# Six unused products of constants ahead of every forward transform in the second inverse transform

## The chip, the cores and the metric

The kernel runs on one core of a Trainium2 chip. The metric is the device time of one execution in microseconds (us); the time before is the median of three runs. The engines are TensorE (PE, with its weight loads PEld), VectorE (DVE), ScalarE (ACT), GpSimd (POOL) and SyncE (SP), which issues DMAs.

## What is computed

The program has two layers on an input of 4 x 32 images of 128 x 128. The first is an operator layer: a spectral attention over the 32 images of a batch, then two mixing layers with a Fourier convolution each. The second is an attention over tokens and a mixture of experts. The change lies between the two mixing layers of the first:

```python
attn = fno_layer(attn, proj_w, proj_skip_w, proj_skip_b, (H, W))
attn = instance_norm(attn + tokens, attn_norm_g, attn_norm_b)
m = instance_norm(attn, norm2_g, norm2_b)
m = fno_layer(m, mixer_w1, mixer_skip_w1, mixer_skip_b1, (H, W), norm=(mixer_norm_g1, mixer_norm_b1), act=_gelu)
m = fno_layer(m, mixer_w2, mixer_skip_w2, mixer_skip_b2, (H, W), norm=(mixer_norm_g2, mixer_norm_b2))
out = instance_norm(m, mixer_out_g, mixer_out_b) + attn
```

`fno_layer` keeps the lowest 34 x 17 modes of a Fourier transform, multiplies them with weights, transforms back, and adds a scaled copy of its input.

## The kernel before

The stages stand in `build`, one after the other. `stage_inverse` is called three times, with `kind` 'proj', 'mix1' and 'mix2'; each call transforms the modes of all 128 images back into pixels. The change concerns the second call, `mix1`, which also does the gelu and the first half of the next layer's forward transform.

The images are in `images_b`, one row of pixels per partition. `image_sets` cuts them into 33 sets of at most four images: a quad `q` is 12 images (the last one 8), and its three sets `j` = 0, 1, 2 take every third image of it. For each set `b` the engines do this:

- TensorE: `first(q)` once a quad, 12 products with 128 columns (L1207 to L1209); `second(b)`, three products with 512 columns that give the pixels of the set in one of four PSUM banks (L1220 to L1222); `forward(b)`, one float32 product per image with 34 columns (L1230), which the profile shows as two records each. Its bank is number 6 or 7 in turn, of which it fills 4 x 34 columns.
- DVE: `linear(b + 1)` (L1340), `combine(b)` (L1382), which adds the pixels to the linear part, `gelu_statistics(b - 1)` (L1356), `halved(b - 3)` (L1364), and once a quad `half(q + 2)` (L1325).
- ACT: the gelu of set `b` (L1307), `affine(b)`, four activations (L1281), `copied(b - 2)` (L1272), and once a quad `half(q + 2)` (L1264).
- POOL: an addition and a copy per set (L1186, L1189).
- SP: loads the input images and the next weights at the start of the stage (L1173).

Each engine takes its instructions in the order written; between engines semaphores count. The loop of TensorE is `second(b)`, `forward(b - 2)` and, after the third set of a quad, `first(q + 2)`. `forward(b)` waits for the gelu of its set (`ready`) and for `halved` of set `b - 2`, which reads the same bank. ACT's gelu of set `b` waits for `combine(b)` and, from the third set on, for `forward(b - 2)`. ACT's `half` waits for TensorE's `first`, DVE's `half` for ACT's.

`rows_high` is a constant table of three blocks of 128 columns in 16 bits, filled at the program's start.

Of the kernel before, what the change touches and what calls it, by code (L numbers as in the profile page):

```python
# [1080 lines left out]
            for q in range(QUADS) for j in range(3)]  # L1081

def stage_inverse(nc, held, m, kind, mix=None, ins=None):

# [11 lines left out]
    def width(b):  # L1098
        return len(sets[b][2])
# [4 lines left out]
    def turned(r):  # L1104
        n = len(COEF_BANKS[r])
        return m.ps[2 + r % 6][0:FM, 0:n * P].rearrange("p (t x) -> p t x", x=n)
# [47 lines left out]
    with nc.Block() as block:  # L1154
        @block.sync
        def _(sp):
            if kind == 'proj':
                mix_img = mix.rearrange("t h w -> h t w")
                for q in range(QUADS):
                    if q >= 4:  # L1160
                        sp.wait_ge(s.used, 3 * (q - 3))
                    t = slice(12 * q, min(NI, 12 * q + 12))
                    sp.dma_start(m.b[:, t, :], mix_img[:, t, :]).then_inc(arrived[q % 4], 16)
                    if q == 3:
                        sp.wait_ge(s.cleared, 1)
                        load_mixer(sp, m, ins, 1, s.weights)
            if kind == 'mix1':
                x_img = ins['x'].rearrange("b t h w -> h (b t) w")
                for q in range(QUADS):
                    t = slice(12 * q, min(NI, 12 * q + 12))  # L1170
                    if q >= 4:
                        sp.wait_ge(arrived[q % 4], 16 * (q // 4))
                    sp.dma_start(m.a[:, t, :], x_img[:, t, :]).then_inc(arrived[q % 4], 16)  # L1173
                load_mixer(sp, m, ins, 2, s.weights)
                sp.wait_ge(s.weights, 32)
# [19 lines left out]
        @block.tensor  # L1195
        def _(pe):
            def first(q):
                if q == 0:
                    pe.wait_ge(s.high, len(COEF_BANKS))
                    pe.wait_ge(s.low, len(COEF_BANKS))  # L1200
                if q >= 2:
                    pe.wait_ge(s.blow, q - 1)
                for i, g in enumerate(range(4 * q, min(4 * q + 4, TRIPLES))):
                    n = min(3, NI - 3 * g)
                    part = m.ps[q % 2][0:n * FM, i * NW:i * NW + NW]
                    ch, cl = (c[:, 3 * g:3 * g + n, :].rearrange("p t x -> p (t x)") for c in (m.coefH, m.coefL))
                    pe.matmul(part, ch, m.colsH, start=True, stop=False)  # L1207
                    pe.matmul(part, ch, m.colsL, start=False, stop=False)
                    mm = pe.matmul(part, cl, m.colsH, start=False, stop=True)  # L1209
                mm.then_inc(s.first, 1)  # L1210

            def second(b):
                q, j, gs = sets[b]
                if j == 0:
                    pe.wait_ge(s.blow, q + 1)
                if b >= 4:
                    pe.wait_ge(s.used, b - 3)
                out = m.ps[2 + b % 4][:, 0:len(gs) * NW]
                part = slice(0, len(gs) * NW)
                pe.matmul(out, m.rowsH[:, j, :], m.halfH[:, q % 2, part], start=True, stop=False)  # L1220
                pe.matmul(out, m.rowsL[:, j, :], m.halfH[:, q % 2, part], start=False, stop=False)
                pe.matmul(out, m.rowsH[:, j, :], m.halfL[:, q % 2, part], start=False, stop=True).then_inc(s.rows, 1)  # L1222

            def forward(b):

                pe.wait_ge(s.ready, b + 1)
                if b >= 2:
                    pe.wait_ge(s.halved, b - 1)
                for i in range(width(b)):
                    mm = pe.matmul(m.ps[6 + b % 2][:, i * FM:i * FM + FM], m.ust[:, b % 2, i, :], m.dft17,  # L1230
                                   start=True, stop=True)
                mm.then_inc(s.forward, 1)

            if kind == 'proj':
                pe.wait_ge(s.sized, 1)
                pe.matmul(m.ps[0][:, 0:1], m.unity, m.col[:, 24:25], start=True, stop=True).then_inc(s.total, 1)
            for r, xs in enumerate(COEF_BANKS):
                if r >= 6:
                    pe.wait_ge(s.high, r - 5)
                    pe.wait_ge(s.low, r - 5)  # L1240
                for i, xf in enumerate(xs):
                    mm = pe.transpose(turned(r)[:, :, i], m.coef[:, xf, :], m.ident)
                mm.then_inc(s.turned, 1)
            first(0)
            first(1)
            for b in range(len(sets)):
                second(b)
                if kind == 'mix1' and b >= 2:
                    forward(b - 2)
                q, j, _ = sets[b]  # L1250
                if j == 2 and q + 2 < QUADS:
                    first(q + 2)
            if kind == 'mix1':
                forward(len(sets) - 2)
                forward(len(sets) - 1)
# [1484 lines left out]
def build(nc, ins, const, where, out, upto=99):  # L2740
    with ExitStack() as ctx:
        mix = nc.dram_tensor("mixed_scratch", (NI, NH, NW), F32, kind="Internal").ap()
        spill = nc.dram_tensor("normed_scratch", (2, NI * P, D), F16, kind="Internal").ap()
        m = memory(nc, ctx, where)
        held, ffn = [], []
        stages = [
            lambda: stage_tokens(nc, held, m, ins, const),
            lambda: stage_modes(nc, held, m),
            lambda: stage_scores(nc, held, m),
            lambda: stage_mix(nc, held, m, mix),  # L2750
            lambda: stage_inverse(nc, held, m, 'proj', mix=mix, ins=ins),
            lambda: stage_factors(nc, held, m),
            lambda: stage_inverse(nc, held, m, 'mix1', ins=ins),
            lambda: stage_mixer(nc, held, m),
            lambda: stage_inverse(nc, held, m, 'mix2'),
            lambda: stage_maps(nc, held, m, ins),
            lambda: stage_attention(nc, held, m, ins, spill, ffn[0]),
            lambda: stage_ffn(nc, held, m, out, spill, ffn[0]),
        ]
        for i, stage in enumerate(stages[:upto]):  # L2760
            if i == 6:
                nc.clear_and_free_semaphores(held)
                held.clear()
                nc.all_engine_barrier()
                ffn.append(ffn_semaphores(nc, held))
            stage()
# [27 lines left out]
```

## Time and profile before

| | us |
|---|---|
| median of three runs | 2229.76 |
| lowest and highest of them | 2220.68, 2231.22 |
| the profiled execution | 2228.9 |
| its span, first to last instruction | 2226.9 |
| second inverse transform, from its first product to its last | 319.6 to 445.2 |

The whole span has PE busy 2006.6 us (90%), DVE 1875.4 us (84%), ACT 1619.5 us (73%) and POOL 694.7 us (31%). These are averages over stages that have different limits; the stage of the change takes 126 us of the 2227.
### The profile page before, as it was taken

Reading aid. Unit: us, or ns where it says so; the run is one execution under the profiler, and the core shown is the slowest. Engines: PE = TensorE matmul, PEld = TensorE weight load, DVE = VectorE, ACT = ScalarE, POOL = GpSimd, SP = SyncE. Lnnn points to the kernel's source line nnn. Section 1 sums busy time; section 2 is a strip of 40 time slices with the busy share of each in tenths; the row PEclk is TensorE's granted clock in tenths of the full one; section 3 lists DMA queues with packets and bytes.
Section 4 is the critical chain, followed back from the end, with each engine's and each line's share of the span. In section 5 each row is a group of like instructions: output and inputs, shape, how many; then the busy total and the mean of one; then the engine's idle time right before and its main releaser. Section 6 shows DMA issues by size and latency. Waiting matters only on the chain. (4 is left out here: it accounts for less than half of the span.)

```text
span 2226.9 us, 30049 instructions
## 1 busy us (share of the span) xinstructions
PE 2006.6 (90%) x10118; PEld 1023.2 (46%) x10118; DVE 1875.4 (84%) x3484; ACT 1619.5 (73%) x2293; POOL 694.7 (31%) x670
## 2 busy tenths in 40 slices
PE   8765858956799999999999999999999999998878
PEld 7723426633344444444444444444444444433333
DVE  4767888878778888898999888999988998898887
ACT  1445226656588888889888888888887888876777
POOL 1026404524702012021342120442200231216878
PEclk9977655555799999999999999999999999999999
DMA  9003642000100000000100000001010010004211
GB/s 314 17 21 146 161 117 51 1 1 6 28 2 20 1 10 1 10 10 1 25 20 15 10 7 4 19 16 24 10 24 15 6 25 10 6 15 91 72 39 48
DMA packets 171583, 78.99 MB, mean 35 GB/s; under 512 B 101268, under 2 KB 169108, under 8 KB 169893
## 3 DMA queue, kind: packets, MB, share of 16 engines
q1 hardware_dynamic: 166036, 75.57, 13.1%
q10 hardware_dynamic: 5392, 1.51, 0.3%
q8 instruction: 80, 1.31, 0.2%
q14 instruction: 75, 0.61, 0.1%
HBM read 36.91 MB, written 24.12 MB: 27 GB/s over the span
## 5 line engine op out<-in xcount | busy, mean ns | idle before, releaser
L2064 ACT ACTIVATE inner<-banks,key_bias,scales 128x1024 f32<-128x1024 f32 x512 | 616.2, 1204 | 181.9 <-PE banks L1908 175.3
L2242 DVE TENSOR_TENSOR weights_low<-weights,weights_high 128x1024 f16<-128x1024 f32 x512 | 700.0, 1367 | 17.1
L2071 ACT ACTIVATE weights<-inner 128x1024 f32<-128x1024 f32 x512 | 541.1, 1057 | 43.1 <-DVE weights_low L2242 28.0
L2238 DVE CAST weights_high<-weights 128x1024 f16<-128x1024 f32 x512 | 395.6, 773 | 124.1 <-ACT weights L2071 105.0
L1908 PE MATMUL banks<-queries_high,keys_high 128*128 128x512 f16 x1024 | 305.5, 380 | 5.0 <-ACT inner L2064 4.5
L1923 PE MATMUL banks<-weights_high,tokens_high 128*128 128x512 f16 x1024 | 304.6, 379 | 1.8 <-DVE weights_high L2238 1.6
L1908 PE MATMUL banks<-queries_low,keys_high 128*128 128x512 f16 x1024 | 305.5, 380 | 0.0
L1923 PE MATMUL banks<-weights_low,tokens_high 128*128 128x512 f16 x1024 | 304.5, 379 | 1.1 <-DVE weights_low L2242 1.1
L1908 PE MATMUL banks<-queries_high,keys_low 128*128 128x512 f16 x1024 | 305.2, 380 | 0.0
L1923 PE MATMUL banks<-weights_high,tokens_low 128*128 128x512 f16 x1024 | 304.6, 379 | 0.0
L2336 POOL CAST sums_high<-sums 128x512 f16<-128x512 f32 x30 | 35.9, 1196 | 709.9 <-ACT sums L2054 692.0
L2613 ACT ACTIVATE scaled<-banks,gates 128x128 f32<-128x128 f32 x512 | 146.8, 373 | 59.1 <-PE banks L2572 58.8
L1923 PEld LDWEIGHTS banks<-weights_high,tokens_high 128*128 128x128 f16 x1024 | 99.6, 98 | 124.0 <-DVE weights_high L2238 3.8
L1908 PEld LDWEIGHTS banks<-queries_low,keys_high 128*128 128x128 f16 x1024 | 100.4, 98 | 121.5 <-issue 1.1
L1923 PEld LDWEIGHTS banks<-weights_low,tokens_high 128*128 128x128 f16 x1024 | 99.5, 98 | 123.5 <-DVE weights_low L2242 5.1
L1908 PEld LDWEIGHTS banks<-queries_high,keys_low 128*128 128x128 f16 x1024 | 100.4, 98 | 121.4 <-issue 1.1
L1923 PEld LDWEIGHTS banks<-weights_high,tokens_low 128*128 128x128 f16 x1024 | 100.2, 98 | 120.9
L1908 PEld LDWEIGHTS banks<-queries_high,keys_high 128*128 128x128 f16 x1024 | 97.8, 98 | 103.0 <-ACT inner L2064 7.5
L2570 PE MATMUL banks<-expert_weights_high,normed_high 128*128 128x512 f16 x256 | 97.9, 383 | 26.9 <-DVE residual_and_scaled L2673 23.7
L2673 DVE SCALAR_TENSOR_TENSOR residual_and_scaled<-banks,gates,residual_and_scaled 128x128 f32<-128x128 f32 x384 | 110.0, 342 | 0.1
L2720 POOL TENSOR_TENSOR scaled_halves<-scaled 128x512 f32<-128x512 f32 x64 | 82.0, 1281 | 71.9 <-ACT scaled L2613 71.0
L2572 PE MATMUL banks<-expert_weights_high,normed_low 128*128 128x512 f16 x256 | 98.1, 383 | 0.0
(643 smaller groups left out, 3119.8 us busy)
## 6 DMA issues: line engine op xcount, KB each, us to landing
images_b<-in_x SPq DMA_DIRECT2D x32, 256.0 KB, 9.2
images_a<-in_x SPq DMA_DIRECT2D x8, 1024.0 KB, 9.9
mixed_scratch<-images_a SPq DMA_DIRECT2D x4, 2048.0 KB, 14.0
result<-group_result SPq DMA_DIRECT2D x32, 256.0 KB, 2.3
images_b<-mixed_scratch SPq DMA_DIRECT2D x10, 768.0 KB, 4.9
images_a<-in_x SPq DMA_DIRECT2D x10, 768.0 KB, 9.3
normed_scratch<-maps_and_expert_weights SPq DMA_DIRECT2D x56, 128.0 KB, 2.1
mixer_weights<-in_L_conv_mixer_w SPq DMA_DIRECT2D x4, 272.0 KB, 6.3
```

Of the source, the lines that this page charges most:

```text
L1908: mm = pe.matmul(m.ps[2 * (t % 2) + h], key[:, par, part], query[:, q, 512 * h:512 * h + 512], start=(i == 0), stop=(i == 2))
L1923: mm = pe.matmul(m.ps[4 + h], value[:, par, k, :], weight[:, t % DEEP, 512 * h:512 * h + 512], start=(k == 0 and i == 0), stop=(k == KT - ...
L2064: act.activation(m.inner[:, t % 2, :], m.pair[t % 2], ACT.Exp, scale=m.fs[:, 1:2], bias=m.kb[:, c // QN % 2, k:k + 1]).then_inc(s.inner, 1)
L2071: act.activation(m.wt[:, t % 2, :], m.inner[:, t % 2, :], ACT.Exp).then_inc(s.outer, 1)
L2238: vec.tensor_copy(m.wH[:, t % DEEP, :], m.wt[:, t % 2, :]).then_inc(s.high, 1)
L2242: vec.tensor_tensor(m.wL[:, t % DEEP, :], m.wt[:, t % 2, :], m.wH[:, t % DEEP, :], ALU.subtract)\
L2336: after(pool.tensor_copy(m.oH[:, part], m.oS[:, part]))
L2570: pe.matmul(bank, m.lnH[:, t % RING, j, :], m.w8H[:, cols], start=True, stop=False)
L2572: pe.matmul(bank, m.lnL[:, t % RING, j, :], m.w8H[:, cols], start=False, stop=True)\
L2613: o = act.activation(m.pb[:, n % 4, e, :], m.ps[ABANK[n % 2]][:, e * D:e * D + D], ACT.Copy, scale=m.gate[:, n, 4 + e:5 + e])
L2673: vec.scalar_tensor_tensor(out=m.u[:, n % 8, :], in0=m.ps[DBANK[n % 3]][:, e * D:e * D + D], scalar=m.gate[:, n, e:e + 1], in1=acc, op0=AL ...
L2720: pool.tensor_tensor(m.half[:, i % 2], m.pb[:, slot:slot + 2, 0:2], m.pb[:, slot:slot + 2, 2:4], ALU.add)\
```

## The change

Every `forward(b)` of the stage issues six more products, after its waits and before its own products. They multiply two blocks of `rows_high` (256 columns) by the first block and write columns 256 to 511 of the bank of the set, which nobody reads. Result and order of everything else are as before.

```diff
+FILL = 6
+
+
 def stage_inverse(nc, held, m, kind, mix=None, ins=None):
...
                 pe.wait_ge(s.ready, b + 1)
                 if b >= 2:
                     pe.wait_ge(s.halved, b - 1)
+                for _ in range(FILL):
+                    pe.matmul(m.ps[6 + b % 2][:, 256:512], m.rowsH[:, 0, :], m.rowsH[:, 1:3, :], start=True, stop=True)
                 for i in range(width(b)):
                     mm = pe.matmul(m.ps[6 + b % 2][:, i * FM:i * FM + FM], m.ust[:, b % 2, i, :], m.dft17,
                                    start=True, stop=True)
```

On TensorE, around two sets in the middle of the stage, the program before has this row of instructions (names: `banks` PSUM, `table` the transform's constants, `row_stats_and_image_stage` the gelu's output, which rows of the trace shorten to `ow_stats_and_image_stage`):

```order
L1220 MATMUL banks<-half_inverse_high,rows_high 128x512
L1221 MATMUL banks<-half_inverse_high,rows_low 128x512
L1222 MATMUL banks<-half_inverse_low,rows_high 128x512
L1230 MATMUL banks<-table,row_stats_and_image_stage 128x34 x4
L1207 MATMUL banks<-cols_high,spare 102x128
```

And after the change, with line numbers three or five higher:

```order
L1223 MATMUL banks<-half_inverse_high,rows_high 128x512
L1224 MATMUL banks<-half_inverse_high,rows_low 128x512
L1225 MATMUL banks<-half_inverse_low,rows_high 128x512
L1233 MATMUL banks<-rows_high 128x256 x6
L1235 MATMUL banks<-table,row_stats_and_image_stage 128x34 x4
L1210 MATMUL banks<-cols_high,spare 102x128
```

The six products stand between the second step of one set and the forward transform of another; nothing else on TensorE, and nothing on the other engines, has another place.

## Rows read from the trace of the kernel before

**Rows 1.** Stretches: busy time of each engine (instructions), then granted clock, DMA.

```profile
core 0: us, PE busy (x) PEld busy (x) DVE busy (x) ACT busy (x) POOL busy (x), PEclk, DMA share, GB/s
319.60:326.20 6.60, 6.46 (x33) 3.68 (x33) 3.94 (x11) 2.46 (x3) 0.00 (x0) 0.51 1.21 290
327.00:330.00 3.00, 2.93 (x27) 2.36 (x27) 2.95 (x11) 2.69 (x8) 1.27 (x1) 0.99 1.20 291
338.50:384.30 45.80, 41.59 (x180) 30.85 (x180) 37.31 (x125) 29.95 (x77) 22.57 (x24) 0.50 0.16 34
...
395.79:445.20 49.41, 45.31 (x192) 34.58 (x192) 40.65 (x138) 33.68 (x90) 26.71 (x30) 0.50 0.00 1
350.00:360.00 10.00, 9.99 (x45) 7.69 (x45) 7.88 (x26) 6.39 (x17) 5.65 (x6) 0.50 0.00 0
...
500.00:520.00 20.00, 19.90 (x81) 9.38 (x80) 19.55 (x64) 20.00 (x53) 14.97 (x12) 0.50 0.01 1
```

**Rows 2.** TensorE in order of time, one quad.

```profile
start us, us, engine line op out<-in xcount [idle before <-releaser]
384.34 1.89 PE L1230 MATMUL banks<-table,ow_stats_and_image_stage 128*128 128x34 f32 x8 [1.05 <-DVE features L1364]
386.04 0.62 PE L1220 MATMUL banks<-half_inverse_high,rows_high 102*128 102x512 f16 x1
...
386.88 0.63 PE L1222 MATMUL banks<-half_inverse_low,rows_high 102*128 102x512 f16 x1
387.30 1.76 PE L1230 MATMUL banks<-table,ow_stats_and_image_stage 128*128 128x34 f32 x8
388.99 0.34 PE L1207 MATMUL banks<-cols_high,spare 34*102 34x128 f16 x1
...
390.44 0.61 PE L1220 MATMUL banks<-half_inverse_high,rows_high 102*128 102x512 f16 x1
...
391.69 1.76 PE L1230 MATMUL banks<-table,ow_stats_and_image_stage 128*128 128x34 f32 x8
393.26 0.62 PE L1220 MATMUL banks<-half_inverse_high,rows_high 102*128 102x512 f16 x1
...
394.10 0.63 PE L1222 MATMUL banks<-half_inverse_low,rows_high 102*128 102x512 f16 x1
395.79 1.04 PE L1230 MATMUL banks<-table,ow_stats_and_image_stage 128*128 128x34 f32 x4 [1.05 <-DVE features L1364]
```

**Rows 3.** TensorE's waits, 338.5 to 446 us.

```profile
engine line waited for: us in total, times, longest us
PE banks L1230 <- DVE features L1364: 14.8, 9, 6.1
...
PE banks L1230 <- ACT ow_stats_and_image_stage L1307: 0.5, 1, 0.5
```

**Rows 4.** ACT and DVE in the same quad, in order of time.

```profile
388.28 0.74 DVE L1382 SCALAR_TENSOR_TENSOR modes<-banks,small,modes 128x512 f32<-128x512 f32 x1
...
389.15 0.63 ACT L1307 ACTIVATE ow_stats_and_image_stage<-modes 128x512 f32<-128x512 f32 x1 [0.49 <-DVE modes L1382]
...
391.39 0.57 ACT L1264 CAST half_inverse_high<-banks 102x512 f16<-102x512 f32 x1
...
391.99 0.69 DVE L1325 TENSOR_TENSOR half_inverse_low<-banks,half_inverse_high 102x512 f16<-102x512 f32 x1 [2.00 <-ACT half_inverse_high L1264]
...
395.36 0.28 DVE L1364 SCALAR_TENSOR_TENSOR features<-banks,features 128x136 f16<-128x136 f32 x1
```

**Rows 5.** TensorE in order of time, the last set of the stage.

```profile
440.08 0.41 PE L1220 MATMUL banks<-half_inverse_high,rows_high 102*128 102x256 f16 x1
440.28 0.42 PE L1221 MATMUL banks<-half_inverse_high,rows_low 102*128 102x256 f16 x1
440.50 0.42 PE L1222 MATMUL banks<-half_inverse_low,rows_high 102*128 102x256 f16 x1
```

**Rows 6.** TensorE in order of time, where the clock was granted in full.

```profile
327.07 1.08 PE L1230 MATMUL banks<-table,ow_stats_and_image_stage 128*128 128x34 f32 x8 [0.63 <-ACT ow_stats_and_image_stage L1307]
328.08 0.26 PE L1207 MATMUL banks<-cols_high,spare 34*102 34x128 f16 x1
...
328.88 0.39 PE L1220 MATMUL banks<-half_inverse_high,rows_high 102*128 102x512 f16 x1
...
329.55 1.59 PE L1230 MATMUL banks<-table,ow_stats_and_image_stage 128*128 128x34 f32 x8
```

## The prediction

> **What bounds the kernel now.** I read three things in this order: the stretches of the second inverse transform with their granted clock, then one period of it on TensorE, then what ACT and DVE do in that same period.
>
> The stretches [rows 1] show that the stage runs at half clock. From 338.5 us to 445.2 us the granted clock is 0.50 throughout, which is the 1.2 GHz level; only a short piece near its start (327 to 330 us) was granted 0.99. TensorE is shown busy 41.59 us of 45.80 and 45.31 us of 49.41, so it has little room, but it does have some.
>
> The period is one quad of images, which is three sets. On TensorE [rows 2] it goes from the forward transform that starts at 384.34 us to the one at 395.79 us: 11.45 us. The wait in it returns eight times with like length [rows 3]. In it stand three forward transforms (L1230), three second steps (L1220 to L1222) and one first step (L1207 to L1209). Start to start, where nothing is waited for, a second step takes 387.30 - 386.04 = 1.26 us and 391.69 - 390.44 = 1.25 us, a forward transform 386.04 - 384.34 = 1.70, 388.99 - 387.30 = 1.69 and 393.26 - 391.69 = 1.57 us, and the first step 390.44 - 388.99 = 1.45 us. The third second step starts its last product at 394.10 us; with the 0.42 us that one product of 512 columns takes (386.88 to 387.30), TensorE is out of work at 394.52 us and stands until 395.79 us, 1.27 us. The profile calls it 1.05 us, because its bars contain the drain of the last product. So a period is 10.18 us of work and 1.27 us of waiting, and it is always the same wait: for `halved` (DVE L1364).
>
> The list of waits [rows 3] gives the whole stage: that wait occurs 9 times, 14.8 us in all, the longest 6.1 us. The long one is at the start of the stage, ahead of 338.56 us. The other eight make 8.7 us by the bars, about 8 x 1.27 = 10.2 us by the starts; another 0.5 us stands before the last set.
>
> ACT and DVE [rows 4] show why TensorE waits and why the stage takes 11.45 us a quad. In the third set of a quad ACT does the gelu at 389.15 us, four affines, a copy, and only then the half at 391.39 us; DVE has waited 2.00 us for that half when it starts at 391.99 us, and everything behind it, up to `halved` at 395.36 us, is late by as much. That chain closes the period, and TensorE is a short step behind it.
>
> **The change part by part.** It removes nothing and moves nothing between engines. It adds 33 x 6 = 198 products of 256 columns to TensorE, in `forward`, after its two waits and ahead of its own products. No semaphore is added. The written columns 256 to 511 of the bank are read by nobody, since a forward transform fills 4 x 34 = 136 columns; so DVE, ACT, POOL and the DMA queues issue what they did before.
>
> The price of one product: the only products of 256 columns in this stage are those of the last set [rows 5]; they start at 440.08, 440.28 and 440.50 us, 0.20 to 0.22 us apart, at the half clock. Half of the 0.42 us of 512 columns is 0.21 us too. All six have the same stationary operand, which in the rows is loaded beside the running product and costs nothing of its own. I take 6 x 0.213 = 1.28 us a set at half clock. At full clock [rows 6] three products of 512 columns and the load before the next step take 329.55 - 328.88 = 0.67 us, so six of 256, the same number of columns, take about 0.65 us.
>
> What of it is on the path: at half clock a period has 10.18 + 3 x 1.28 = 14.02 us of TensorE work, against 11.45 us. The 1.27 us of waiting are swallowed, then TensorE sets the period. Do the others keep up with 14.0 us? The closest chain: the gelu of the third set also waits for the forward transform of two sets before, which stands right behind the new products. It ends at 388.99 us now and at 390.27 us then, so that gelu goes from 389.15 to about 390.47 us, 1.32 us later, and so do the half, DVE's half and `halved`, whose reader could then start at 395.79 + 1.32 = 397.11 us. TensorE itself arrives at the same place after two more sets of products, at 394.52 + 2 x 1.28 = 397.08 us. Both agree within 0.03 us, so the period becomes 14.0 to 14.1 us by either count: 2.6 us more per quad.
>
> The sum for the stage: the products of the first two sets run before 338.56 us, in a place where TensorE waits 6.1 us anyway, and cost nothing. The other 31 sets bring 31 x 1.28 = 39.7 us (the three narrow sets at the end have six products as well). From this go the waits that they fill, 10.2 + 0.5 = 10.7 us. That leaves **+29.0 us** if the clock stays at half.
>
> What the clock does. The change makes TensorE's stream denser, and the stage's start shows that a dense stretch can raise the clock: from 319.60 to 326.20 us the engine ran first and second steps almost without a gap (6.46 us busy), and 327 to 330 us was granted 0.99 [rows 1]. In the changed kernel the longest run without a forward transform in it is first step, second step, six products: 1.45 + 1.25 + 1.28 = 4.0 us, once a quad; the others are 2.5 us. Against a lasting rise stands the third inverse transform: from 500 to 520 us TensorE is busy 19.90 us of 20.00 with products of 512 columns and is granted 0.50 all the same [rows 1]. So I expect a rise once or twice in nine quads, for about the 3 us that one lasted here; each gives back at most what it lasts. I take -3 us, between 0 and -10.
>
> The Trainium skill, page "TensorE: Matmul & The Clock Gate", section "What's actually happening", says that the half clock is the default and that activity lifts it. By that rule alone the added products would bring the stage to full clock and the time would be that of the first rival. This trace bears it out only in part: from 350 to 360 us the engine is shown busy 9.99 us of 10.00 at a granted 0.50 [rows 1].
>
> The sum against the profiled execution: 2226.9 us of span and 2.0 us around it, 2228.9 us, which lies 0.9 us under the median of 2229.76. 2228.9 + 29.0 - 3 = 2254.9, so **2255 us**.
>
> **The rivals.**
>
> *The clock rises and stays.* This one ends on the other side. Its place is the forward transform of each set, its price the same six products at full clock. A forward transform then takes 328.08 - 327.07 = 1.01 us, a second step 0.67, the first step 328.88 - 328.08 = 0.80 [rows 6]: a period has 3 x (1.01 + 0.67 + 0.65) + 0.80 = 7.8 us of TensorE work, under 11.45 us, and everything is hidden. Little is won, because the chain through ACT's half does not contain TensorE at full speed: the third gelu of the quad waits for DVE's L1382, which ends at 388.28 + 0.74 = 389.02 us, as much as for the forward transform, whose bar ends at 387.30 + 1.76 = 389.06 us [rows 2, 4]. That is under 0.1 us a quad, and about 1 us in the last forward transforms, which stand alone. 2228.9 - 2 = 2227 us. It decides once more than about nine tenths of the stage run at 1.0. For it: the 0.99 after the dense start. Against it: 500 to 520 us, and that at full clock TensorE would wait for 3.6 us of every 11.45, where the 3 us at 0.99 ended with 2.93 us busy out of 3.00.
>
> *The clock rises in about half of the stage.* Half of 29 us: 2243 us.
>
> *ACT and DVE fall behind as well.* The two counts above were equal within 0.03 us; if each of the three delayed gelus of a quad adds to the chain, not only the third, it grows by up to another 1.28 us a quad, 9 x 1.28 = 11.5 us: 2255 + 11 = 2266 us. Against it: in the first two sets of a quad DVE still has work in hand.
>
> *The products do not bite.* They would be free if TensorE's wait covered them: that needs 3.84 us a quad, and it has 1.27. Two products a set would be covered, six are not. Or they run faster than their columns; the starts in [rows 5] give no ground for it. 2229 us.
>
> **How the numbers follow.** Half clock with short rises, 2246 to 2262 us: 0.74. Clock risen nearly throughout, 2224 to 2231 us: 0.10. Half of the stage, 2236 to 2246 us: 0.07. A longer chain on ACT and DVE, 2262 to 2270 us: 0.06. No bite: 0.03. The range is 2240 to 2264 us and leaves out the first rival, the products without bite, the lower edge of the half case and the upper part of the longer chain, together about 0.2. A measurement of this kernel can tell about 0.5%, 11 us, from no change. Faster by more than that: 0.02, only by luck with the clock in the later stages. Within it: 0.14, from the risen clock, the products without bite and the edge of the half case. Slower: 0.84.
>
> **What would show it.** The new line's 198 products at half clock start 0.21 us apart; a quad takes 14.0 us between the same two forward transforms; TensorE's wait for L1364 is nearly gone; the granted clock from 340 us to the stage's end is 0.50, apart from one to three pieces of some 3 us; the stage ends some 26 us later, and the stages behind it keep their lengths. It is wrong if the clock in that stretch is granted near 1.0 (then the time is near 2227 us), or if the quads come to 14.0 us but `halved` or the gelu is again what TensorE waits for.

## The result, and the profile after

The changed kernel takes 2252.95 us (median of 4 runs, 2249.91 to 2255.36); the kernel before takes 2228.4 us (median of 4, 2220.68 to 2231.22). The ratio is 1.0117, with a 95% interval from 1.0098 to 1.0137: 1.2% slower, 24.6 us. Forecast were 2255 us and a range of 2240 to 2264.

The profiled execution has a span of 2248.1 us, 21.2 us more than before. The stage itself, from its first product to the first product of the next stage, takes 152.5 us (314.83 to 467.34 us) against 126.3 us (319.61 to 445.92 us), 26.2 us more. The code ahead of the stage, which is the same in both, was 4.8 us shorter in this execution, and what follows took 1780.8 us against 1781.0. So all that the change costs lies in the stage.

Line numbers are three higher from `stage_inverse` on and five higher behind the new lines: L1233 are the new products, L1235 the forward transform, L1369 `halved`, L1312 the gelu, L1269 and L1330 the halves on ACT and DVE.

The stretches after the change (columns as in [rows 1]); the second one answers to the two long ones there:

```profile
core 0: us, PE busy (x) PEld busy (x) DVE busy (x) ACT busy (x) POOL busy (x), PEclk, DMA share, GB/s
315.60:467.30 151.70, 148.53 (x672) 108.59 (x670) 97.91 (x334) 81.88 (x207) 60.51 (x66) 0.50 0.19 45
333.20:467.30 134.10, 133.16 (x603) 99.09 (x603) 84.45 (x294) 71.24 (x185) 54.87 (x60) 0.50 0.06 13
500.00:520.00 20.00, 18.97 (x92) 9.44 (x93) 14.57 (x43) 18.74 (x48) 12.56 (x10) 0.58 0.00 1
```

The granted clock is 0.50 from 315.6 us to the end of the stage. From the third set on TensorE has no idle time left to speak of: 133.16 us busy of 134.10. The last line is again a piece of the third inverse transform, an earlier one than before, as that stage starts 21 us later here; it has 0.58.

TensorE in order of time, one quad after the change; it answers to [rows 2]:

```profile
start us, us, engine line op out<-in xcount [idle before <-releaser]
...
394.19 1.76 PE L1235 MATMUL banks<-table,ow_stats_and_image_stage 128*128 128x34 f32 x8
395.88 0.34 PE L1210 MATMUL banks<-cols_high,spare 34*102 34x128 f16 x1
...
397.33 0.61 PE L1223 MATMUL banks<-half_inverse_high,rows_high 102*128 102x512 f16 x1
...
398.16 0.63 PE L1225 MATMUL banks<-half_inverse_low,rows_high 102*128 102x512 f16 x1
398.58 1.49 PE L1233 MATMUL banks<-rows_high 102*128 102x256 f16 x6
399.87 1.76 PE L1235 MATMUL banks<-table,ow_stats_and_image_stage 128*128 128x34 f32 x8
401.43 0.62 PE L1223 MATMUL banks<-half_inverse_high,rows_high 102*128 102x512 f16 x1
...
402.27 0.63 PE L1225 MATMUL banks<-half_inverse_low,rows_high 102*128 102x512 f16 x1
402.70 1.49 PE L1233 MATMUL banks<-rows_high 102*128 102x256 f16 x6
403.98 1.76 PE L1235 MATMUL banks<-table,ow_stats_and_image_stage 128*128 128x34 f32 x8
405.55 0.62 PE L1223 MATMUL banks<-half_inverse_high,rows_high 102*128 102x512 f16 x1
...
406.81 1.49 PE L1233 MATMUL banks<-rows_high 102*128 102x256 f16 x6
408.09 1.12 PE L1235 MATMUL banks<-table,ow_stats_and_image_stage 128*128 128x34 f32 x5
```

From one forward transform to the same one a quad later it is 408.09 - 394.19 = 13.90 us. The six new products take 399.87 - 398.58 = 1.29 us and 403.98 - 402.70 = 1.28 us. The wait is gone: where it stood, behind the third second step, the last product starts at 402.27 us, and the next block follows 0.43 us later (before it was 1.69 us, 394.10 to 395.79). The forward transform in that place takes 405.55 - 403.98 = 1.57 us; before, the one behind the wait took 1.70.

The group of the new products, and TensorE's waits from 333 us to the end of the stage, answering to [rows 3]:

```profile
L1233 PE MATMUL banks<-rows_high 102*128 102x256 f16 x198 | 48.9, 420 | 2.2 <-DVE features L1369 1.5 <-ACT ow_stats_and_image_stage L1312 0.6
```

```profile
PE banks L1233 <- DVE features L1369: 1.5, 1, 1.5
```

Of 14.8 us in 9 waits one of 1.5 us is left, at the start of the stage. ACT and DVE in the quad shown, answering to [rows 4]:

```profile
396.04 0.63 ACT L1312 ACTIVATE ow_stats_and_image_stage<-modes 128x512 f32<-128x512 f32 x1 [1.78 <-issue]
...
398.28 0.57 ACT L1269 CAST half_inverse_high<-banks 102x512 f16<-102x512 f32 x1
...
398.88 0.69 DVE L1330 TENSOR_TENSOR half_inverse_low<-banks,half_inverse_high 102x512 f16<-102x512 f32 x1 [3.53 <-ACT half_inverse_high L1269]
...
402.24 0.28 DVE L1369 SCALAR_TENSOR_TENSOR features<-banks,features 128x136 f16<-128x136 f32 x1
```

The gelu of the third set waits for nothing that the profile shows beside its row; it starts when the forward transform's bar ends (394.19 + 1.76 = 395.95 us). DVE now waits 3.53 us for ACT's half, not 2.00. `halved` ends at 402.52 us, and its reader, the products at 402.70 us, starts as soon as TensorE is through with the second step. Before, `halved` ended at 395.64 and its reader started 0.15 us later; so here the two come together almost to the tenth.

### The profile page after: what moved, and what is told of

The parts are those of the page before. It is cut to its first block and busy times, and to the rows that moved or that the text cites. A ratio compares the mean times of both kernels' runs of the same rounds, so it can differ in the third digit from the quotient of the medians.

```text
span 2248.1 us, 30445 instructions
## 1 busy us (share of the span) xinstructions
PE 2038.0 (91%) x10316; PEld 1047.6 (47%) x10316; DVE 1870.0 (83%) x3484; ACT 1619.1 (72%) x2293; POOL 693.4 (31%) x670
```

## The experiments

The theory: at half clock the products make TensorE the engine that sets the quad. The rivals: the chain over the gelu, ACT's half, DVE's half and `halved` sets it; the clock rises and hides the products; a product costs something else than its columns.

**Two products instead of six.**

```diff
-FILL = 6
+FILL = 2
```

> Two products of 256 columns a set instead of six. By TensorE's sum alone a quad has 10.2 + 3 x 0.43 = 11.5 us of work against a period of 11.45 us, so nearly nothing is seen: 0 to +2 us. By the chain (TensorE waits for halved, its products delay the forward transform, the gelu of two sets on waits for that forward transform, and halved is behind it) the chain grows twice a quad by 0.43 us, once behind the wait for halved and once ahead of the gelu: +0.86 us a quad, about +7 us in all. I hold the chain to be part of it: +7 us. The granted clock stays at 0.50 in the stage.

2234.24 us against 2225.99 us, ratio 1.0039 (1.0024 to 1.0054): +8 us. A quad takes 12.11 us (376.76 to 388.87) against 11.45. TensorE's waits in that kernel, and one forward transform with the gelu that waits for it:

```profile
PE banks L1233 <- DVE features L1369: 5.4, 9, 0.9
```

```profile
380.40 1.76 PE L1235 MATMUL banks<-table,ow_stats_and_image_stage 128*128 128x34 f32 x8
380.70 0.74 DVE L1387 SCALAR_TENSOR_TENSOR modes<-banks,small,modes 128x512 f32<-128x512 f32 x1
...
382.24 0.63 ACT L1312 ACTIVATE ow_stats_and_image_stage<-modes 128x512 f32<-128x512 f32 x1 [0.93 <-DVE modes L1387]
```

TensorE still waits in every quad, so its own sum isn't what made the quad longer. DVE's L1387 is through at 381.44 us, the forward transform's bar ends at 382.16, and the gelu starts at 382.24: it waited 0.7 us for the forward transform, where before both came at the same time. Two products are not hidden in a wait of 1.27 us, because they stand in the chain that makes the wait: once behind the wait and once ahead of that forward transform.

**Six narrow products.**

```diff
-                    pe.matmul(m.ps[6 + b % 2][:, 256:512], m.rowsH[:, 0, :], m.rowsH[:, 1:3, :], start=True, stop=True)
+                    pe.matmul(m.ps[6 + b % 2][:, 256:320], m.rowsH[:, 0, :], m.rowsH[:, 1, 0:64], start=True, stop=True)
```

> Six products of 64 columns a set instead of 256. If a product costs its columns, 64 of them take 0.053 us at half clock and six 0.32 us: by TensorE's sum nothing (0.96 us a quad fit in the wait of 1.27 us), by the chain 2 x 0.32 = 0.64 us a quad, about +5 us. If a product has a price of its own near 0.2 us, whatever its columns, the result is that of the change, +25 us.

2237.74 us against 2225.99, ratio 1.0055 (1.0041 to 1.007): +12 us, between the two. A quad takes 12.22 us (387.65 to 399.87), the stage 134.4 us, 8.1 us more than before. TensorE in order of time:

```profile
386.46 0.63 PE L1225 MATMUL banks<-half_inverse_low,rows_high 102*128 102x512 f16 x1
387.65 0.48 PE L1233 MATMUL banks<-rows_high 102*128 102x64 f16 x6 [0.56 <-DVE features L1369]
387.94 1.90 PE L1235 MATMUL banks<-table,ow_stats_and_image_stage 128*128 128x34 f32 x8
389.65 0.62 PE L1223 MATMUL banks<-half_inverse_high,rows_high 102*128 102x512 f16 x1
...
390.91 0.53 PE L1233 MATMUL banks<-rows_high 102*128 102x64 f16 x6
391.25 1.90 PE L1235 MATMUL banks<-table,ow_stats_and_image_stage 128*128 128x34 f32 x8
393.08 0.34 PE L1210 MATMUL banks<-cols_high,spare 34*102 34x128 f16 x1
```

Six products take 0.29 us behind the wait and 0.34 us elsewhere (390.91 to 391.25 us), so a product costs its columns, 0.057 us for 64. What I had left out is the forward transform behind them. The one behind the wait takes 389.65 - 387.94 = 1.71 us, as before (1.70). But the one ahead of the gelu takes 393.08 - 391.25 = 1.83 us, where it took 1.69 before (387.30 to 388.99 us). So the chain grows by 0.29 + 0.34 + 0.14 = 0.77 us a quad, and 0.77 us are seen. The rest of the 12 us lies behind the stage in the profiled execution (1784.8 us against 1781.0) and is not explained.

**The products in another place.** Six products ahead of the second step, not of the forward transform (sets 2 to 32):

```diff
+                if kind == 'mix1' and b >= 2:
+                    for _ in range(6):
+                        pe.matmul(m.ps[2 + b % 4][:, 256:512], m.rowsH[:, 0, :], m.rowsH[:, 1:3, :], start=True, stop=True)
                 out = m.ps[2 + b % 4][:, 0:len(gs) * NW]
```

> The six products stand ahead of the second step (sets 2 to 32) instead of ahead of the forward transform, so that the gelu no longer waits behind them. If TensorE's sum sets the period (14.0 us a quad), the place does not matter: +24 to +27 us as in the change. If the delayed gelu is what costs, the chain has only one of the two delays left, 11.45 + 1.28 = 12.7 us a quad: about +11 us.

2251.6 us against 2225.99, ratio 1.0118 (1.0102 to 1.0135), and 13.90 us a quad, both as in the change. With six products the place does not matter.

**DVE's half later.** No products; in `mix1`, `half(q + 2)` moves from the end of a quad's third set to the end of the next quad's first:

```diff
                 q, j, _ = sets[b]
-                if j == 2 and q + 2 < QUADS:
+                if kind == 'mix1' and j == 0 and 0 < q < QUADS - 1:
+                    half(q + 1)
+                if kind != 'mix1' and j == 2 and q + 2 < QUADS:
                     half(q + 2)
```

> No products. DVE takes its half of a quad later: not at the end of the third set, where it waits 2.00 us for ACT's half, but at the end of the next quad's first set, behind halved; the reader of that half comes a quad later. If ACT's half, DVE's half and halved are the chain that closes a quad of 11.45 us, this takes the half out of it, and TensorE's 10.05 us of work at half clock are next: 10.1 to 10.5 us a quad, -8 to -11 us. If something else closes the quad (the gelu's own chain or TensorE), nothing changes: 0 to -2 us.

2215.35 us against 2228.08, ratio 0.9943 (0.993 to 0.9955): 12.7 us faster than the kernel before, and the fastest kernel here. In order of time:

```profile
385.69 1.76 PE L1230 MATMUL banks<-table,ow_stats_and_image_stage 128*128 128x34 f32 x8
...
388.52 1.76 PE L1230 MATMUL banks<-table,ow_stats_and_image_stage 128*128 128x34 f32 x8
...
392.61 0.57 ACT L1264 CAST half_inverse_high<-banks 102x512 f16<-102x512 f32 x1
...
392.92 1.76 PE L1230 MATMUL banks<-table,ow_stats_and_image_stage 128*128 128x34 f32 x8
393.16 0.75 DVE L1382 SCALAR_TENSOR_TENSOR modes<-banks,small,modes 128x512 f32<-128x512 f32 x1 [0.52 <-PE banks L1222]
...
394.81 0.68 DVE L1325 TENSOR_TENSOR half_inverse_low<-banks,half_inverse_high 102x512 f16<-102x512 f32 x1
...
395.75 1.76 PE L1230 MATMUL banks<-table,ow_stats_and_image_stage 128*128 128x34 f32 x8
```

DVE's half (394.81 us) waits for nothing, and a quad takes 395.75 - 385.69 = 10.06 us, which is TensorE's work alone. So the chain closed the quad before, and TensorE was next behind it.

**The same with six, and with two products.** The edits are the two above together, with `FILL` 6 and 2.

> The same move of DVE's half, with the six products of the change. If TensorE alone sets the quad of 13.9 us in the change, the move gives nothing: the time of the change, +24 to +27 us over the kernel before. If ACT's half was still in the chain beside it, some of the move's gain appears here too: +14 to +18 us.

2254.46 us, ratio to before 1.0115 (1.0097 to 1.0133), 13.90 us a quad: the time of the change. Without the chain nothing is gained, so with six products TensorE alone sets the quad.

> DVE's half moved and two products a set. If the two products alone cost +8 us because they lengthen the chain through ACT's half (12.11 us a quad, with 0.8 us of TensorE's wait left in it), then without that chain a quad is TensorE's sum, 10.06 + 3 x 0.43 = 11.34 us: 0.8 us a quad under e1_two, and about -1 us against the kernel before. If two products cost what they cost for another reason, the quad stays near 12.1 us, or at 10.06 us if they then hide.

2225.93 us against 2227.71, ratio 0.9993 (0.9984 to 1.0003), and 11.34 us a quad, as forecast. The 0.77 us between this and the 12.11 us of two products alone is the chain.

**More products.** `FILL` is 12, 18 and 9.

> Twelve products a set. If the clock stays at half: 31 x 12 x 0.213 = 79 us of products less the 13 us of waits that they fill: +66 us, a quad takes 17.7 us. If this much lifts the clock to 1.0 for most of the stage, a quad has 3 x (1.01 + 0.67 + 1.28) + 0.80 = 9.7 us of work, less than 11.45 us: about 0. A clock that rises for a part of the stage lies between.

> Eighteen products a set. With twelve the clock was granted 1.0 for about a third of the stage. If eighteen hold it at 1.0, a quad has 3 x (0.90 + 0.66 + 1.95) + 0.80 = 11.3 us of TensorE's work, near the 11.45 us of before, and the chain through the gelu some 13 us: 0 to +18 us, less than the twelve cost. If the clock goes on alternating with a third or half at 1.0: between +50 and +70 us. At half clock throughout: 31 x 18 x 0.213 - 13 = +106 us.

> Nine products a set. At half clock throughout, as with six: 31 x 9 x 0.213 = 59.5 us less 13 us of waits filled: +46 us, more than the twelve cost. If the clock rises in part of the stage as with twelve: +25 to +40 us.

Twelve: 2265.96 us, ratio 1.018 (1.0164 to 1.0197), +40 us. Eighteen: 2261.73 us, 1.0148 (1.0126 to 1.017), +34 us, which neither alternative had. Nine: 2254.93 us, 1.0128 (1.0099 to 1.0156), +27 us. So 6, 9, 12 and 18 products cost 25, 27, 40 and 34 us. By the intervals that is 22 to 31, 22 to 35, 37 to 44 and 28 to 38 us: twelve cost more than six and nine, but that eighteen cost less than twelve is at the edge of what these runs can tell. Three stretches of the kernel with twelve, one behind the other, show why the cost doesn't grow with the number; the last line is its whole stage (columns as above):

```profile
354.50:374.90 20.40, 20.40 (x95) 15.06 (x95) 11.59 (x41) 8.65 (x23) 7.08 (x8) 0.50 0.00 1
375.00:385.10 10.10, 7.88 (x68) 6.18 (x67) 6.38 (x22) 6.07 (x16) 4.08 (x5) 1.00 0.01 2
385.20:405.60 20.40, 20.33 (x95) 14.98 (x95) 11.73 (x41) 8.79 (x23) 6.89 (x7) 0.50 0.01 2
...
323.70:483.50 159.80, 147.95 (x880) 111.32 (x880) 99.10 (x334) 81.89 (x207) 60.46 (x66) 0.69 0.19 45
```

The clock goes up and down. Some 20 us at half clock with TensorE busy throughout are followed by 10 us at full clock with 2.2 us of waiting in them, and then it is at half again; a quad takes 17.74 us in the first kind, and one with a piece of the second 12.9 to 13.2. With nine the quads take 15.82 us (10.05 + 3 x 9 x 0.213 = 15.80) until 418.9 us; from there the clock is granted 0.82 on average. With eighteen the stage has 0.88, but TensorE waits again, for `halved`; its stage, its waits, and one quad at full clock:

```profile
316.40:474.70 158.30, 140.40 (x1078) 110.65 (x1078) 98.07 (x334) 81.88 (x207) 60.44 (x66) 0.88 0.20 46
```

```profile
PE banks L1233 <- DVE features L1369: 16.4, 9, 2.3
```

```profile
350.51 2.12 PE L1233 MATMUL banks<-rows_high 102*128 102x256 f16 x18 [1.73 <-DVE features L1369]
352.47 0.98 PE L1235 MATMUL banks<-table,ow_stats_and_image_stage 128*128 128x34 f32 x8
...
363.59 2.13 PE L1233 MATMUL banks<-rows_high 102*128 102x256 f16 x18 [1.73 <-DVE features L1369]
```

The quads that lie wholly at full clock take 363.59 - 350.51 = 13.08 us. It is the chain over the gelu, as expected: the forward transform's bar ends at 353.45 us, and the gelu that waits for it starts at 353.53.

**Eighteen products without that chain.** `FILL` is 18, with DVE's half later.

> DVE's half moved and eighteen products a set. At full clock TensorE's sum of a quad is 3 x (0.85 + 0.66 + 1.95) + 0.80 = 11.2 us, and the chain that gave 13.08 us a quad with eighteen products at full clock is gone. If that sum rules and TensorE has no gap in which the clock falls, the stage runs at 1.0 with 11.2 to 11.5 us a quad: -3 to +5 us against the kernel before. If the gelu's wait for the forward transform closes the quad in any case, 13 us a quad with the clock falling now and then: +20 to +35 us.

2228.52 us against 2227.71, ratio 1.0009 (0.9997 to 1.0021): against the kernel before, 594 products cost nothing that these runs can tell. The long stretch, and TensorE in order of time over one quad:

```profile
330.00:440.00 110.00, 108.48 (x958) 91.59 (x957) 87.30 (x305) 73.19 (x188) 56.23 (x61) 1.00 0.15 34
```

```profile
381.80 0.98 PE L1235 MATMUL banks<-table,ow_stats_and_image_stage 128*128 128x34 f32 x8
382.62 0.38 PE L1223 MATMUL banks<-half_inverse_high,rows_high 102*128 102x512 f16 x1
...
383.27 2.13 PE L1233 MATMUL banks<-rows_high 102*128 102x256 f16 x18
385.23 0.98 PE L1235 MATMUL banks<-table,ow_stats_and_image_stage 128*128 128x34 f32 x8
...
386.94 0.39 PE L1223 MATMUL banks<-half_inverse_high,rows_high 102*128 102x512 f16 x1
...
389.57 0.98 PE L1235 MATMUL banks<-table,ow_stats_and_image_stage 128*128 128x34 f32 x8
...
393.00 0.98 PE L1235 MATMUL banks<-table,ow_stats_and_image_stage 128*128 128x34 f32 x8
```

The clock is granted 1.00 for 110 us. Eighteen products take 385.23 - 383.27 = 1.96 us, the forward transform 382.62 - 381.80 = 0.82 us, and a quad 393.00 - 381.80 = 11.20 us, TensorE's sum. Against the kernel with the half moved and no products (10.06 us a quad) it is still 13 us slower.

## Why the prediction was right, and where it was not

**What bounds the kernel.** Right: the chain through ACT's half closed a quad of 11.45 us, with TensorE's 10.05 to 10.18 us of work next behind it. Moving DVE's half shows both.

**The price of a product.** Right: 0.213 us was taken; six take 1.28 to 1.29 us, and narrow ones cost by their columns.

**The quad.** 14.0 to 14.1 us were forecast, 13.90 came. The term that was too large is the forward transform behind the wait: it was carried over with 1.70 us, and where products run ahead of it it takes 1.57. The forecast that the chain and TensorE's sum come out equal within 0.03 us fits as well: `halved` is ready just before its reader gets to it, and taking the chain away changes nothing.

**The sum of the stage.** From the third set on +29.0 us were forecast. In the profiled executions that part takes 467.34 - 333.25 = 134.1 us (from the products of that set) against 445.92 - 338.56 = 107.4: +26.7 us. Of the 2.3 us between, about 1 us is the shorter forward transform, eight times 0.13; the rest lies at the ends of the stage, where more waiting was filled than the 0.5 us I had counted. That the first two sets cost nothing held: to the third set's products it took 18.4 us against 19.0.

**The clock.** -3 us were taken for one or two short rises in the stage. There were none: 0.50 from 315.6 us to the end, also where the kernel before had 0.99 (327 to 330 us). This step failed, and the two misses, -2.3 us and +3 us, nearly cancelled; that the time came within 2 us of the forecast is luck to that extent. Runs of 4.0 us without a forward transform (395.88 to 399.87 us), once a quad, did not raise the clock here; nine products a set did so in the last third of the stage.

**The rivals.** The risen clock was real as a mechanism: with eighteen products and no chain it stays at full. Its condition was not met by six. That the time of that kernel is the time of before does not confirm the rival's price, though. The rival hid the products in the chain of 11.45 us, and with that chain in place and eighteen products a quad at full clock took 13.08 us. Without it a quad is TensorE's sum of 11.20 us, which by chance lies near 11.45. What six products cost at a lasting full clock no run here shows. The Trainium skill says on the page "TensorE: Matmul & The Clock Gate", section "What's actually happening", that activity lifts the default half clock; the runs with 9, 12 and 18 products agree, but bars with hardly a gap go with either level here: 108.48 us busy of 110 at 1.00 with eighteen products and no chain, 120.00 us of 120 (340 to 460 us) at 0.50 with six and no chain. The longer chain played no part with six products.

**A wrong step that the sum didn't need.** The prediction says that two products a set "would be covered" by the wait of 1.27 us a quad. They cost 8 us. The prediction's own count of the chain for six, which has two sets of products in it, gives 11.45 + 2 x 0.43 = 12.3 us for two; it was not made for them. This wait is closed by a chain through TensorE itself, so it isn't room for more work there: the products lengthen the chain by 0.66 us a quad while TensorE goes on waiting. With six this is not seen, because TensorE's sum has overtaken the chain.

## What to carry to other kernels

Before work is put into an engine's idle time, follow what ends that idle time: if the chain comes back through the instructions behind which the work is put, it costs time even when it fits the gap. Here two products and six narrow ones did so, at 8 and 12 us. Added products that raise TensorE's clock did not pay in any run here. With the chain in place TensorE ran into it at full clock, waited, and the clock fell again now and then; the clock stayed at 1.00 through the middle of the stage only where TensorE hardly waited any more. Even where TensorE alone set the quad, eighteen products took more than the risen clock gave back (11.20 us against 10.06). What paid was taking a wait out of DVE's order: 12.7 us without one product.

## What was not expected of the hardware

Half as much again of added work can come at no more time: eighteen products a set cost 34 us and twelve 40, each against its own runs of before, and the profiled stages take 158.4 and 159.9 us, while the clock was granted 0.88 of full speed in the stage against 0.69. And a forward transform takes 1.57 us behind wide products, but 1.70 to 1.71 us behind narrow ones or behind a wait, at the same clock. The rows of the weight loads fit that: the first weight load of a forward transform starts 0.21 us ahead of its first product behind six wide products (403.77 and 403.98 us after the change), but 0.05 us ahead behind narrow ones (387.89 and 387.94) and 0.03 us ahead behind the wait (384.31 and 384.34 before). That the late load is the cause is argued from these rows; no run moves it alone.
